# Graph network on one core: two blocks of VectorE work put at earlier steps of an iteration of the first layer

## The edit

In the first layer alone, the one-hots of the extra tile are made at step 1 of an iteration, in place of step 3, and the attributes are split at step 2, in place of step 4. Both keep their place within a step, behind `bias2`. The other layers are as before.

```diff
 def picked(layer, it, u):
-    if u == 3:
+    if u == (1 if first_layer(layer) else 3):
         compare_extra(layer * NIT + it)
     elif u == 7 and not closing(it):
         reduce_extra(layer, it + 1)
...
 def first(it, u):
     spread(0, it, u)
     bias2(it * U + u + 1, u + 1)
     half_steps(0, it, u, True)
-    if u == 4:
+    if u == 2:
         dve.wait_ge(s_a6st, (it + 2) * (16 * PIECES))
         cut_attr6(it + 2)
     picked(0, it, u)
```

## The computation

```python
h = relu(layernorm(x))
w = kernel_net(edge_attr_6).reshape(-1, 16, 16)      # gelu, gelu, linear: 6 -> 128 -> 128 -> 256
for i in range(4):
    msg = einsum('ei,eio->eo', h[src], w)
    agg = segment_sum(msg, dst) * inv_deg
    h = gelu(agg + h @ root_W[i] + root_b[i])
x = x + h
h = relu(layernorm(x))
msg = einsum('ea,aoi,ei->eo', edge_attr_8, weight_matrix, h[src])
return x + relu(segment_sum(msg, dst) + bias)
```

## Baseline

| what | value |
|---|---|
| median of 3 runs (lowest to highest) | 15227.64 us (15220.75 to 15228.42) |
| the profiled execution: its time, its span | 15223.49 us, 15221.0 us |
| mean granted clock of PE | 0.99 |
| busy share over the span: PE, POOL, DVE, ACT | 96%, 74%, 65%, 24% |
| first layer, 500 to 3000 us: PE busy in each 500 us | 475.54 to 477.20 us |
| POOL, all gathers: busy, idle before them | 11281.5 us, 3900.3 us (3466.6 us of it "issue") |
| granted clock from 1117 to 1121 us, 1121 to 1123 us, 1123 to 1126 us | 1.00, 0.63, 0.68 |
| extra tile's picks in the chain, at 1088.52 us and at 1122.90 us | 2.02 us, 3.07 us |

### One profiled run, no edit

One profiled execution on the slowest core, in us unless ns is written; L12 is line 12 of the kernel. 1 busy time (PEld: TensorE's weight loads), 2 busy tenths in 40 slices (PEclk: granted clock), 3 DMA queues, 4 the chain that ended last, 5 costly groups with the idle time before them and its releaser, 6 DMA issues.

```text
span 15221.0 us, 501386 instructions
## 1 busy us (share of the span) xinstructions
PE 14679.0 (96%) x173278; PEld 13831.3 (91%) x173278; DVE 9950.3 (65%) x29584; ACT 3675.0 (24%) x11155; POOL 11291.5 (74%) x11947
## 2 busy tenths in 40 slices
PE   7999999999999999999999999999999989999998
PEld 6888888888999999999999999999999988888887
DVE  6555566556666666666666666666666666666666
ACT  3444444442111111111111111111111123333332
POOL 6777777776777777767777776777777767777776
PEclk9999999999999999999999999999999999999999
DMA  4333333334444444444444444444444421111111
GB/s 114 105 103 103 103 105 103 103 105 101 92 91 93 91 93 91 92 94 92 92 92 92 92 92 94 93 91 92 92 92 92 91 65 25 24 24 24 24 25 30
DMA packets 1500390, 1260.61 MB, mean 83 GB/s; under 512 B 656602, under 2 KB 1068369, under 8 KB 1499949
## 3 DMA queue, kind: packets, MB, share of 16 engines
q1 hardware_dynamic: 1117378, 1159.83, 26.5%
q0 software_dynamic: 381856, 98.43, 10.1%
q10 hardware_dynamic: 1072, 1.25, 0.0%
HBM read 979.53 MB, written 278.73 MB: 83 GB/s over the span
## 4 chain that ended last, share of the span: by engine, by line
PE 79%; POOL 9%; issue 7%; DVE 4%; DMA 2%; DVEq 0%; POOLq 0%; ACT 0%; SPq 0%; ACTq 0%
PE pz L1170 22%; PE pm L1084 18%; PE ph L1170 17%; POOL xj L738 9%; PE pz L1183 7%; PE ph L1062 4%; PE phalf L1106 3%; PE phalf L1072 2%; DMA xj<-table,idxh 1%; PE phalf L1103 1%; PE ph L1056 1%; PE phalf L1113 1%; DVE xb L1552 1%; PE phalf L1118 1%; DVE zm L1618 1%
## 5 line engine op out<-in xcount | busy, mean ns | idle before, releaser
L738 POOL DMA_INDIRECT xj<-table,idxh x11919 | 11281.5, 947 | 3900.3 <-issue 3466.6
L1170 PE MATMUL pz<-pieces,pick 128*128 128x224 bf16 x42420 | 4403.5, 259 | 0.0
L1170 PEld LDWEIGHTS pz<-pieces,pick 128*128 128x128 bf16 x42420 | 3992.0, 99 | 167.3 <-issue 108.7
L1084 PE MATMUL pm<-xb,h2e 128*128 128x96 f32 x25856 | 3465.7, 277 | 177.3 <-DVE xb L1552 177.3
L1170 PE MATMUL ph<-pieces,pick 128*128 128x224 bf16 x33936 | 3546.9, 260 | 0.0
L1084 PEld LDWEIGHTS pm<-xb,h2e 128*128 128x128 f32 x25856 | 3152.3, 192 | 260.8 <-DVE xb L1552 238.1
L870 ACT COPY mom<-pm 128x384 f32<-128x384 f32 x3232 | 1546.0, 478 | 7606.0 <-PE pm L1084 7601.1
L1170 PEld LDWEIGHTS ph<-pieces,pick 128*128 128x128 bf16 x33936 | 3230.8, 99 | 86.1 <-issue 18.1
L1552 DVE TENSOR_TENSOR xb<-xj,phot 128x384 f32<-128x384 f32 x4040 | 2203.9, 546 | 654.5 <-DMA xj<-table,idxh 615.9
L1603 DVE TENSOR_SCALAR pick<-code,jbase 128x512 bf16<-128x512 f16 x6377 | 1954.0, 375 | 0.0
L1551 DVE COPY hot<-phot 128x24 f32<-128x24 f32 x3232 | 589.5, 182 | 1475.8 <-DMA xj<-table,idxh 1290.5
(11 more groups left out here) (138 smaller groups left out, 8527.7 us busy)
## 6 DMA issues: line engine op xcount, KB each, us to landing
h2e<-h_d SPq DMA_DIRECT2D x2428, 256.0 KB
h_d<-h2e SPq DMA_DIRECT2D x812, 256.0 KB, 3.5
xj<-table,idxh POOLq DMA_INDIRECT x11919
code<-code_d SPq DMA_DIRECT2D x912, 128.0 KB
a_d<-a6s SPq DMA_DIRECT2D x309, 144.0 KB
at6x<-a_d SPq DMA_DIRECT2D x204, 216.0 KB
codex<-code_d SPq DMA_DIRECT2D x506, 64.0 KB
idxh<-in_src_h SPq DMA_DIRECT2D x1012, 8.0 KB
```

What stands on the lines that cost most here:

```text
L738: pool.indirect_dma_start(xj[:, u, k, 0:F], None, table[:, :], bass.IndirectOffsetOnAxis(ap=idxh[:, u // HQ, u % HQ * QT + k:u % HQ * QT + ...
L1084: last = nc.tensor.matmul(pm[u % 2][0:n, t * F * S:(t + 1) * F * S], lhs(t), xb[:, u % 4, t, :, :].rearrange("p i s -> p (i s)"), start=Tr ...
L1170: last = nc.tensor.matmul(pzk[k][t // 2][:, t % 2 * ZW:(t % 2 + 1) * ZW], pick[:, k, j, t * P:(t + 1) * P], pieces[:, j, c, :], start=j == ...
```

## Timing with the edit

The kernel needs nearly the same time, 0.3% more.

The changed kernel takes 15271.38 us (median of 8 runs, 15261.03 to 15275.23), the kernel before 15225.12 us (8 runs, 15218.65 to 15228.42): ratio 1.003, 95% interval 1.002 to 1.0039, slower by some 46 us.

A forecast was written before the change was run, and what follows sets the result against it. In the first layer TensorE waits only for VectorE's xb; moving the split saves 40 us there, but GpSimd's gathers cap it at 28 us plus 6 us of lead, so some 30 us: 15199 us, range 15183 to 15216.

The forecast's parts named there:

- The split at the head of VectorE's unbroken run: First layer, steps 5 and 6: TensorE waits for VectorE's xb; moving the split saves 0.4 us in 101 iterations, 40 us.
- GpSimd caps the gain: First layer: GpSimd's gathers waited little for TensorE, 28 us over the layer, plus 6 us of lead once; gain some 30 us.
- The one-hots fit into VectorE's idle time at step 1: VectorE idles 3.49 us before step 1's bias, so the one-hots fit there; moving them alone should bring nothing.
- The way to the other side: First layer: TensorE waits for gathered rows, its clock drops every iteration, 1.6 us each; about 15318 us; chance of slower 0.08.

## Review

### Why the prediction was wrong

The main cause: at step 1 the seven comparisons that make the extra tile's one-hots stand behind two small operations on VectorE, the product x1 and the comparison place, and behind x1 they hold GpSimd's gather up until all seven are done. In 73 of the 87 iterations between 400 and 3400 us one gather took 1.5 to 2.25 us in place of 0.94. GpSimd was already within about 1% of being the pace of the first layer, so its lost time became the kernel's. The two moves cost 46 us; with the one-hots alone moved, the kernel took 15268.33 us, as much; with the split of the edge attributes alone moved, 15192.3 us, 32 us less than before and inside the forecast's range of 15183 to 15216; and with both moved, but the one-hots put ahead of x1 and place in the same step, 15193.19 us.

- *The split at the head of VectorE's unbroken run in steps 4 to 6 delays the iteration, and about 0.4 us of its 1.25 us comes off.* Right in kind. Alone it gained 32 us, 0.32 us in each of 101 iterations. GpSimd set the pace then, so whether TensorE's side had 0.4 us to give was not seen.
- *GpSimd caps the gain at what it waited for TensorE, some 28 us of the layer.* Right as to who sets the pace; the term was 10 us too small. With the split alone moved, the idle time before a gather fell from 318.6 to 304.8 ns, the usual gap alone; over the layer's 2728 gathers that is 38 us. The forecast counted only the 16 waits that the profile puts down to TensorE; the other 10 us were longer gaps that it calls "issue". The gathers grew by 1.7 ns each, 5 us in all, which leaves the 32 us measured, within 1 us.
- *The one-hots fit into VectorE's idle time at step 1, and moving them should bring nothing.* This is the step that failed. VectorE had the time, 2.67 us idle ahead of the bias even in the changed kernel. But the step took the length of a gather for a constant and put what the comparisons do to it at nothing, without giving a reason; at step 3 the same comparisons had not lengthened one. From 400 to 3400 us the mean gather took 975.6 in place of 945.1 ns. Over the layer's gathers that is 30.5 ns x 2728 = 83 us more, less the 38 us of waits that fell away: 45 us, where 46 were measured.
- *The way to the other side: TensorE, waiting for rows in short stretches, loses its clock in every iteration, which gives about 15318 us.* Not the cause. In the changed kernel the time at TensorE's lower granted clock (1.2 GHz) did rise, from 61 to 130 us between 400 and 3400 us. But with the one-hots alone moved it was 65 us, and the kernel was as slow. With the split alone moved VectorE waited for gathered rows too, 26.8 us in that stretch; the time at the lower clock was 51 us, and the kernel was faster. The slower outcome, to which the forecast gave a chance of 0.08, came by another way than the one it named.

That the order of VectorE's instructions decides, and not the step, was shown twice. In the same step, moving the one-hots ahead of x1 and place took the long gathers away (longest 1112 ns). At the old step, two stand-ins for x1 and place ahead of the one-hots (the same shapes and operations, written to a scratch tile) brought them in: 15265.69 us, from 15224.23, though nothing was moved and nobody reads what the two write. A copy of place alone did not (15225.52 us); x1 alone did, in the changed kernel with the one-hots between x1 and place (15257.89 us). What it is about x1 stays open.

One rival is that the order matters only because it shifts the comparisons against the gathers, by 0.33 us. The traces rule that out. Of the gathers that started within 0.4 us of the first comparison, ahead of it or behind, those of over 1.1 us were 46 of 50 in the changed kernel, 49 of 49 with the one-hots alone moved and 55 of 57 behind x1 alone. They were 0 of 85 in the kernel before, 0 of 64 with the split alone moved, 0 of 53 with the one-hots ahead of x1 and place, and 0 of 74 behind the copy of place.

The Trainium skill bears on this: its page "SBUF — State Buffer", section "Who interferes with whom", says that VectorE and GpSimd share a pair of memory ports, that operations with a scalar operand (`tensor_scalar`, which these comparisons are) can take the pair in a mode that uses both ports, and that the one that issues first then blocks the other for its whole instruction. The traces agree in that a gather that starts shortly ahead of the comparisons, behind x1, is held until VectorE is done; which mode the comparisons run in, no run here shows. By that rule a hold would last one instruction of VectorE. Here it lasted over seven in a row, 1.5 us, where x1 stood ahead; otherwise GpSimd got its turn between two of them, with one comparison of some 360 ns in place of 278 and no gather longer. The measurement decides.

### What to carry to other kernels

Before work is moved into an engine's idle time, look at what else it shares with the engine that is next in line to set the pace: here GpSimd, 1% short of it, whose gathers run beside VectorE's comparisons. A longest duration far above the median in one line's rows shows such a hold at once; a mean hides it (976 against 945 ns). When a hold appears, try another order of the same instructions before giving the move up: the comparisons ahead of the two small operations, in place of behind them, were worth 78 us here.

### What the runs showed of the hardware that was not expected

- Whether seven comparisons of 128x256 hold a gather up depends on the instruction ahead of them. Behind the bias, in the kernel before, 0 of the 2374 gathers between 400 and 3400 us took over 1.1 us; beside comparisons behind x1 and place 73 of 2344 did, behind x1 alone 80 of 2350 (75 of them over 1.3 us), behind a copy of place 6 of 2374.
- In the changed kernel the 46 held gathers that started ahead of the comparisons ended with the last of them, within 0.03 us; the 27 that started inside them ended 0.69 to 0.82 us after the last.
- Two operations of 0.24 us each that feed nothing, put ahead of those comparisons in VectorE's idle time, slowed the kernel by 41 us.
